# Pair A's fine half: a VectorE subtraction in place of a ScalarE negated copy and an accumulating DMA

## The edit

For item A of every unit but the first, ScalarE's negated copy into `v_lo` and the accumulating DMA are dropped. VectorE instead subtracts the coarse half `v_hi` from the item and writes the float16 result into `v_lo`, as it did for unit 0. ScalarE's coarse copy takes over the waits that the negated copy had. The subtraction stands behind `centre(i + 1)` in units with h = 0 and ahead of `rows_end(u + 1, 0)`. TensorE waits for `lo_made` where it waited for the DMA.

```diff
         def fine_ready(u, k):
 
             if k == A:
-                return (lo_made, CH) if isinstance(u, int) and u == 0 else (lo_added[A], 16 * u)
+                return lo_made, u + CH
             return (lo_added[k], 16 * u + 16)
...
-            for n in range(4, 8 * IMAGES):
-                pool.wait_ge(nhi_ready, n)
-                pool.dma_start(v_lo[:, item_kind(n), :], item[:, n % 2, :],
-                               accum_op=ALU.add).then_inc(lo_added[item_kind(n)], 16)
+            for u in range(1, 2 * IMAGES):
+                for k in (B, E0, E5):
+                    add_item(u, k)
...
             def high(u, k):
+                if k == A:
+                    wait_all(act, (rows_ready, 4 * u + 1), (pair_done, 4 * u - 2))
                 nc.scalar.activation(v_hi[:, k, :], item[:, k % 2, :], ACT.Copy).then_inc(hi_ready, 1)
...
-                if ahead:
-                    minus_high(u + 1, A)
                 copy_sum(u, B, 0)
                 if ahead:
                     high(u + 1, A)
...
                 copy_sum(0, B, 0)
-                minus_high(1, A)
                 copy_sum(0, B, 1)
...
+            def fine_a(u):
+                wait_all(dve, (hi_ready, 4 * u + 1), (pair_done, 4 * u - 2))
+                nc.vector.tensor_tensor(v_lo[:, A, :], item[:, A % 2, :], v_hi[:, A, :],
+                                        ALU.subtract).then_inc(lo_made, 1)
+
...
                 if h == 0 and stats:
                     centre(i + 1)
                 if ahead:
+                    fine_a(u + 1)
                     rows_end(u + 1, 0)
                 gather_pair(u, B)
```

More of the change, by code:

```diff
@@ L232, in add_weights, with add_item @@
                 pool.dma_start(dst, src, accum_op=ALU.add).then_inc(done, 16)
-            def add_item(n):
-                pool.wait_ge(nhi_ready, n)
-                pool.dma_start(v_lo[:, item_kind(n), :], item[:, n % 2, :],
-                               accum_op=ALU.add).then_inc(lo_added[item_kind(n)], 16)
+            def add_item(u, k):
+                pool.wait_ge(nhi_ready, 3 * u + k)
+                pool.dma_start(v_lo[:, k, :], item[:, k % 2, :], accum_op=ALU.add).then_inc(lo_added[k], 16)
             for k in range(2):
@@ L243, in _ @@
                             wT[2 * l].rearrange("p (b n) -> p b n", b=KW)[:, 0:3:2, :], outer_added[l])
-            add_item(1)
-            add_item(2)
+            add_item(0, B)
+            add_item(0, E0)
             add_weights(5, ue_lo[:, 0, 2:4, :], tmix[:, 0], inner_added[0])
-            add_item(3)
+            add_item(0, E5)
             add_weights(6, ue_lo[:, 1, 2:4, :], tmix[:, 1], inner_added[1])
-            for n in range(4, 8 * IMAGES):
-                pool.wait_ge(nhi_ready, n)
-                pool.dma_start(v_lo[:, item_kind(n), :], item[:, n % 2, :],
-                               accum_op=ALU.add).then_inc(lo_added[item_kind(n)], 16)
+            for u in range(1, 2 * IMAGES):
+                for k in (B, E0, E5):
+                    add_item(u, k)
         @block.scalar
```

## What the kernel has to compute

```python
def _gn(v, G=32, eps=1e-5):
    B_, C_, H_, W_ = v.shape
    g = v.reshape(B_, G, C_ // G, H_, W_)
    m = jnp.mean(g, axis=(2, 3, 4), keepdims=True)
    s = jnp.var(g, axis=(2, 3, 4), keepdims=True)
    return ((g - m) / jnp.sqrt(s + eps)).reshape(v.shape)

# _L0_conv_ref: 3x3 convolution by FFT, pad 1, output cut to 64x64
x = x + _L0_conv_ref(_gn(x), L0_conv_weight)
```

## The kernel as it stood

| what | value |
|---|---|
| measured time, median of 3 | 2734.54 us |
| the profiled execution, its time | 2734.12 us |
| the profiled execution, its span | 2732.3 us |
| PE (TensorE matmul) busy | 2676.5 us (98%) |
| DVE (VectorE) busy | 2364.7 us (87%) |
| ACT (ScalarE) busy | 2209.7 us (81%) |
| POOL (GpSimd) busy | 225.6 us (8%) |
| software DMA queue, share of 16 engines | 37.8% |
| mean granted TensorE clock | 0.993 |

### Profiler output for the unedited kernel

How to read it: one execution, slowest core, us unless ns; L and a number is a source line. 1 busy time by engine, 2 the same in 40 slices (tenths; PEclk the granted TensorE clock), 3 DMA queues, 4 the chain that set the end, 5 groups by cost and what they waited for, 6 DMA issues and landing times.

```text
span 2732.3 us, 39325 instructions
## 1 busy us (share of the span) xinstructions
PE 2676.5 (98%) x15396; PEld 1509.5 (55%) x15396; DVE 2364.7 (87%) x2355; ACT 2209.7 (81%) x2003; POOL 225.6 (8%) x272
## 2 busy tenths in 40 slices
PE   3999999999999999999999999999999999999998
PEld 2455555555555555555555555555555555555555
DVE  8788888888898888898888988888988888888886
ACT  7888787887887888878878878888888888788773
POOL 1100000000000000000000000000000000000000
PEclk7999999999999999999999999999999999999999
DMA  5666766766757657667667566676666676675753
GB/s 154 148 150 134 177 141 144 175 137 148 162 132 167 158 123 172 148 142 171 145 139 176 130 155 166 123 169 156 132 169 147 138 177 137 148 174 127 159 116 93
DMA packets 75054, 406.95 MB, mean 149 GB/s; under 512 B 8304, under 2 KB 8816, under 8 KB 41968
## 3 DMA queue, kind: packets, MB, share of 16 engines
q0 software_dynamic: 37840, 135.55, 37.8%
q1 hardware_dynamic: 37152, 270.81, 27.4%
HBM read 136.58 MB, written 134.22 MB: 99 GB/s over the span
## 4 chain that ended last, share of the span: by engine, by line
PE 91%; DVE 4%; DMA 3%; ACT 2%; issue 1%; DVEq 0%; ACTq 0%; SPq 0%
PE prod L515 68%; PE prod L530 23%; DMA v_lo<-item 1%; DMA xbuf<-in_x_dram 1%; DMA out_dram<-xbuf 1%; DVE xbuf L758 0%; ACT v_lo L301 0%; DVE first L766 0%; ACT xbuf L262 0%; DVE sumdiff L740 0%; DMA xbuf<-in_L_conv_weight_dram 0%; DVE item L660 0%; DVE diff L707 0%; ACT v_hi L305 0%; PE prod L575 0%
## 5 line engine op out<-in xcount | busy, mean ns | idle before, releaser
L515 PE MATMUL prod<-v_hi,u_hi 128*128 128x504 f16 (+1 forms) x3072 | 1170.8, 381 | 35.4 <-DVE v_lo L692 25.4
L515 PE MATMUL prod<-v_lo,u_hi 128*128 128x504 f16 (+1 forms) x3072 | 1170.6, 381 | 0.0
L515 PE MATMUL prod<-v_hi,u_lo 128*128 128x504 f16 (+1 forms) x3072 | 1170.2, 381 | 0.0
L301 ACT ACTIVATE v_lo<-item 128x2048 f16<-128x2048 f32 x255 | 485.6, 1904 | 102.0 <-DVE item L667 74.7
L530 PE MATMUL prod<-v_hi,ue_hi 128*128 128x256 f16 x2048 | 558.8, 273 | 1.7 <-ACT first L327 1.6
L530 PE MATMUL prod<-v_hi,ue_lo 128*128 128x256 f16 x2048 | 558.7, 273 | 0.0
L530 PE MATMUL prod<-v_lo,ue_hi 128*128 128x256 f16 x2048 | 558.7, 273 | 0.0
L515 PEld LDWEIGHTS prod<-v_hi,u_hi 128*128 128x128 f16 x3072 | 301.3, 98 | 395.3 <-issue 33.8
L515 PEld LDWEIGHTS prod<-v_hi,u_lo 128*128 128x128 f16 x3072 | 301.4, 98 | 364.8 <-issue 3.1
L515 PEld LDWEIGHTS prod<-v_lo,u_hi 128*128 128x128 f16 x3072 | 301.3, 98 | 356.8 <-issue 2.2
L305 ACT ACTIVATE v_hi<-item 128x2048 f16<-128x2048 f32 x255 | 484.7, 1901 | 0.0
(11 more groups left out here) (105 smaller groups left out, 2231.8 us busy)
## 6 DMA issues: line engine op xcount, KB each, us to landing
xbuf<-in_x_dram SPq DMA_DIRECT2D x128, 1024.0 KB, 10.5
out_dram<-xbuf SPq DMA_DIRECT2D x128, 1024.0 KB, 4.2
v_lo<-item POOLq DMA_DIRECT2D x255, 512.0 KB, 6.2
xbuf<-in_L_conv_weight_dram SPq DMA_DIRECT2D x1, 1152.0 KB, 5.0
item<-in_L_conv_weight_dram SPq DMA_DIRECT2D x1, 1152.0 KB, 7.4
ue_lo<-xbuf POOLq DMA_DIRECT2D x2, 256.0 KB, 4.1
u_lo<-v_lo POOLq DMA_DIRECT2D x1, 384.0 KB, 5.0
u_lo<-sumdiff POOLq DMA_DIRECT2D x1, 384.0 KB, 7.7
```

Of the source, the lines that this page charges most:

```text
L301: nc.scalar.activation(v_lo[:, k, :], item[:, k % 2, :], ACT.Copy, scale=-1.0).then_inc(nhi_ready, 1)
L515: ins = nc.tensor.matmul(bank[:, :, o0:o1], w[:, 2 * k + b, col:col + P], v[:, ci, :, b, o0 + kw - 1:o1 + kw - 1], start=(b == 0 and n == ...
```

## A guess before measuring

TensorE, 98% busy, was taken to bound the kernel, its repeated part unchanged. The first unit's net +3.6 us, less 0.2 us, gave 2734.5 + 3.4 = 2737.9 us, range 2734.0 to 2741.5.

## On the chip

The kernel now needs 1.6% more time.

The kernel after takes 2779.32 us (median of 3, 2778.22 to 2779.54) against 2734.54 us before: a ratio of 1.0162, 95% interval 1.0148 to 1.0176, or 44.8 us more. It is slower by 1.6%.

What follows compares the result with a forecast made beforehand.

Steps and rivals of the forecast that it cites:

- The step that failed: VectorE ahead of the gathering of pair A: idles 219.7 us, 6.9 us per image, against 4.9 us added, so it fits.
- The size of the added operation: VectorE's new 128x2048 subtraction: 2.45 us each, from 1.225 us on half the columns; 63 of them, 154 us in all.
- The first unit's delay: Pair A of unit 1 starts 8.3 us late, its 4.74 us ScalarE wait goes: net +3.6 us; another 0.2 us may go.
- The strongest way to the other side: Units with statistics: VectorE and ScalarE chain up, TensorE waits some 0.5 us per image, about 2753 us; slower side's chance 0.20.
- Taking work off ScalarE and the DMA: Removes 63 ScalarE copies of 1.90 us, about 120 us, and 63 accumulating DMAs; the repeated part should keep its time.
- the two as equal: Clock behind the first unit's gap: half for some 4 us, about 2 us lost, the same for the longer gap; cancels.

Runs made afterwards that it cites:

- E5: Not a run: the second end-row item of a unit, whose rows VectorE finishes and ScalarE copies; the run labelled e5_more_idle is not named here.

## Afterwards

### Why the prediction was wrong

**Main cause.** The forecast was 2737.9 us, 3.4 us more than before; measured were 2779.32 us, 44.8 us more. VectorE and ScalarE form a loop that does not pass through TensorE: VectorE's rows of E5 (the second end-row item of a unit), ScalarE's copies of E5, behind them in ScalarE's queue the second sum of pair A, VectorE's gathering of pair A, and all of VectorE's work until the next rows of E5. With 2.29 us more of VectorE work in each of an image's two units this loop takes 84.69 us, and TensorE needs 83.20. The difference of 1.49 us, in some 30 images, is the loss. With the sum put ahead of the copies of E5 on ScalarE, and the subtraction kept on VectorE, the kernel took 2734.56 us, against 2735.05 us for the kernel before in the same session. With 2.28 us of unrelated VectorE work per unit put into the kernel before, and nothing else changed, it took 2778.94 us.

**The step that failed: VectorE idles 6.9 us per image ahead of the gathering of pair A, 4.9 us are added, so the added work fits.** The 219.7 us that VectorE idled there were taken as room. Most of it was hand-off time, which added work elsewhere in the loop does not use up. The trace of the kernel before shows this already. Its timeline, VectorE, L740 being the gathering:

```profile
1202.06 1.23 DVE L740 SCALAR_TENSOR_TENSOR sumdiff<-sumdiff,extra 128x1024 f32<-128x1024 f32 x1 [1.57 <-ACT sumdiff L317]
...
1243.94 1.23 DVE L740 SCALAR_TENSOR_TENSOR sumdiff<-sumdiff,extra 128x1024 f32<-128x1024 f32 x1 [4.43 <-issue]
...
1285.78 1.23 DVE L740 SCALAR_TENSOR_TENSOR sumdiff<-sumdiff,extra 128x1024 f32<-128x1024 f32 x1 [1.56 <-ACT sumdiff L317]
```

(VectorE has room there and its marks drift: the first and the last of these rows are 83.72 us apart, the average is 83.22.) The 1.56 and 4.43 us come back in the kernel after as 1.55 and 4.41 us: VectorE finishes the rows of E5 and waits while ScalarE makes one copy of E5 (1.55 us) or two (4.41 us) and then the sum. In the repeated part of the kernel before these two waits never fall below 1.55 and 4.41 us; on average they are 1.73 and 4.86 us, by the rows below. The floor is the hand-off, and only what is above it was room. VectorE's waits in the kernel before, from 200 to 2600 us, 28.8 images of 83.20 us (total us, times, longest):

```profile
DVE sumdiff L740 <- issue: 141.0, 29, 5.6
...
DVE sumdiff L740 <- ACT sumdiff L317: 50.2, 29, 2.1
DVE item L729 <- DMA v_lo<-item: 36.0, 31, 2.0
...
DVE item L660 <- DMA v_lo<-item: 28.6, 23, 1.9
```

These sum to 255.8 us, 8.9 us per image. Less the two hand-offs of together 5.96 us, 2.9 us were room. The added work is 2 x 2.288 = 4.58 us by the new group's records, so 1.7 us per image stick out; by the rise of VectorE's busy total, 133.7 us for 63 subtractions, it is 4.2 us and 1.3 stick out. Measured were 1.49. The sum could have been made from the trace before. That the hand-off is no room for work outside it, and room for work inside it, is also seen from the other side: with 2.28 us of VectorE work added to the kernel after in the upper unit of each image, between the rows of E5 and the gathering, it took 2778.15 us, no more than without.

**The size of the added operation was nearly right.** Twice the 1.225 us of half the columns gave 2.45 us; it took 2.288 us. From 1024 to 2048 columns the time grew by 1.06 us and not by 1.225, so some 0.16 us of it do not grow with the columns. The Trainium skill, "VectorE: DVE Perf Modes", in the section on the TRN2 errata, gives (N + 151)/0.96 ns for a float32 `tensor_tensor` addition on N columns. That makes an estimate of 2291 ns for 2048 and 1224 ns for 1024. This trace agrees, with 2288 and 1225 ns for a subtraction that writes float16.

**The first unit's delay came as forecast, but it did not stay in the time.** The forecast had one term beside the room: pair A of unit 1 (the lower half of image 0) starts 8.3 us late, behind the statistics of image 1, the wait of 4.74 us inside it goes, and 3.6 us net remain, less 0.2. The timeline after shows the gap, VectorE and TensorE:

```profile
100.04 2.29 DVE L703 TENSOR_TENSOR v_lo<-item,v_hi 128x2048 f16<-128x2048 f32 x1
...
102.44 0.58 PE L512 MATMUL prod<-v_hi,u_hi 128*128 128x512 f16 x1 [8.13 <-issue]
...
146.98 0.38 PE L512 MATMUL prod<-v_hi,u_hi 128*128 128x512 f16 x1
```

The last row is the start of pair A of unit 2. In the kernel before it is

```profile
143.38 0.38 PE L515 MATMUL prod<-v_hi,u_hi 128*128 128x512 f16 x1
```

The gap is 8.13 us, the wait of 4.74 us is gone, and unit 2 starts 3.6 us later. The forecast then carried this delay to the end, and that step failed too. With the sum moved up and the subtraction kept, the gap is the same and unit 2 starts 3.0 us late (146.38 us), but unit 3 only 1.76 us late (188.59 against 186.83), and the profiled span is 1.1 us longer (2733.5 against 2732.3). In the times nothing is left of it: 2734.56 against 2735.05 us, with an interval of -3.0 to +2.2 us for the difference, which leaves out +3.4. In unit 2 of the kernel before TensorE waited 1.5 us for copies of ScalarE, with the sum moved 0.4 us; that is 1.1 of the 1.2 us given back in this unit. Where the rest went is open.

**The strongest way to the other side named the right engines, but another link and too low a price.** It was that VectorE and ScalarE chain up behind the added work and TensorE waits for a fine half by some 0.5 us per image, 2753 us. They did chain up. TensorE waited for ScalarE's first copy of pair B, not for a fine half, and the loss was 1.5 us per image. The prediction does not work its 0.5 us out, and no run shows it.

**Taking work off ScalarE and the DMA brought nothing.** The forecast had no gain for it in the repeated part, and that held: 117 us of ScalarE work and 63 DMAs went, and the kernel that kept both, with only VectorE's work added, took the same time (2778.94 beside 2779.32 us). The Trainium skill, "Perfetto Trace Analysis", section "Optimization Strategies", advises for an idle matmul engine to "optimize those engines that are blocking the critical path". These runs agree, with a refinement: ScalarE was in the loop that held TensorE, but the copies taken off it were not on that path, and what gave the time back was the order of its queue, not less work.

### What to carry to other kernels

Before work is moved onto an engine with idle time, split that time. A wait that never falls below a floor (here 4.41 and 1.55 us), and whose floor is the length of another engine's work in answer to this one's, is a hand-off; it is room only for work put inside it. Add up the loop (the engine's busy time plus the hand-offs) and set it against the period of the engine that bounds; here 2.9 us of 8.9 us were real room. If a loop binds, look at what stands in the partner's queue ahead of the instruction that closes it: here ScalarE's second sum of pair A moved ahead of the copies of E5 gave back 45 us, while moving up the copy that TensorE was seen waiting for gave back nothing (2782.91 us). This is one kernel; the way of splitting idle time was not tried on another.

### What the runs showed that was not expected

In the kernel before, TensorE stood for 4.74 us in the first unit, and the granted clock was 0.50 in the 3.60 us behind that gap and 0.88 in the next 4.00. After the change it stood for 8.13 us. The windows of the kernel after (stretch, its length, PE busy, PEclk, DMA share, GB/s):

```profile
94.20:102.40 8.20, 0.11 (x1) 0.74 0.00 0
102.40:106.00 3.60, 3.56 (x9) 0.50 1.09 144
106.00:110.00 4.00, 4.00 (x15) 0.70 0.01 1
110.00:114.00 4.00, 4.00 (x20) 1.00 0.00 0
```

TensorE resumes at the lower of its two levels (0.50, 1.2 GHz) and is at the upper one (1.00, 2.4 GHz) again from 110 us on: 0.50 x 3.60 + 0.30 x 4.00 = 3.0 us of clock lost. The shorter gap lost 0.50 x 3.60 + 0.12 x 4.00 = 2.3 us behind it. A gap nearly twice as long cost 0.7 us more of clock; the prediction had taken the two as equal. The gaps of 1.24 us in each image cost none: the granted clock of the kernel after was 1.00 from 150 to 2600 us.
